# GpSimd's product with C waits for the first drive of the next group instead of the second

**Trace summary.** One profiled execution on the slowest core, in us unless ns is written; L12 is line 12 of the kernel. 1 busy time (PEld: TensorE's weight loads), 2 busy tenths in 40 slices (PEclk: granted clock), 3 DMA queues, 4 the chain that ended last, 5 costly groups with the idle time before them and its releaser, 6 DMA issues. The chain is left out here.

```text
span 1376.5 us, 19796 instructions
## 1 busy us (share of the span) xinstructions
PE 1149.6 (84%) x5740; PEld 872.3 (63%) x5740; DVE 1292.9 (94%) x1664; ACT 983.4 (71%) x1810; POOL 971.5 (71%) x511
## 2 busy tenths in 40 slices
PE   2927999799997989799789969799888988896875
PEld 2604665466665767587667757677667766685763
DVE  7599999989999999999999999999999999999991
ACT  1526566356564889888788878888898888886870
POOL 0204789889875577776878768787777768876884
PEclk9958999899999999999899999999999999898998
DMA  9794546666564577677677667778676767767751
GB/s 336 277 409 175 162 154 216 235 206 187 178 215 139 197 193 224 209 224 188 189 209 225 204 178 216 204 209 213 195 219 204 223 170 225 205 197 196 208 166 16
DMA packets 124490, 281.91 MB, mean 205 GB/s; under 512 B 16912, under 2 KB 66208, under 8 KB 124256
## 3 DMA queue, kind: packets, MB, share of 16 engines
q1 hardware_dynamic: 94240, 231.63, 52.6%
q0 software_dynamic: 29280, 45.88, 14.2%
q10 hardware_dynamic: 864, 3.15, 0.6%
HBM read 222.69 MB, written 61.57 MB: 207 GB/s over the span
## 5 line engine op out<-in xcount | busy, mean ns | idle before, releaser
L1054 POOL TENSOR_TENSOR scanbuf<-scanbuf,spreadbuf 128x1024 f32<-128x1024 f32 x256 | 643.1, 2517 | 239.9 <-DVE y L1136 233.5
L1146 DVE TENSOR_TENSOR_SCAN scanbuf<-scanbuf,state,y 128x512 f32<-128x512 f32 x384 | 468.3, 1258 | 0.0
L830 ACT ACTIVATE scanbuf<-region,am 128x512 f32<-128x512 f32 x512 | 340.2, 715 | 107.9 <-DVE scanbuf L1146 61.3
L1136 DVE TENSOR_TENSOR y<-region,spreadbuf 128x512 f32<-128x512 f32 x512 | 380.1, 785 | 0.0
L638 PE MATMUL y<-ident,scanbuf 128*128 128x128 f32 x2048 | 282.5, 283 | 88.1 <-POOL scanbuf L1054 87.6
L638 PEld LDWEIGHTS y<-ident,scanbuf 128*128 128x128 f32 x2048 | 243.6, 146 | 138.0 <-POOL scanbuf L1054 114.1
L597 PE MATMUL fh<-moebuf,wp 128*128 128x256 f32 x992 | 252.2, 400 | 26.9 <-ACT moebuf L842 23.9
L1065 POOL DMA_INDIRECT out<-moebuf,iy x124 | 230.0, 1855 | 59.7 <-DMA out<-xa 26.1
L597 PEld LDWEIGHTS fh<-moebuf,wp 128*128 128x128 f32 x992 | 191.5, 200 | 78.5 <-ACT moebuf L842 33.3
L1146 DVE TENSOR_TENSOR_SCAN scanbuf<-scanbuf,y 128x512 f32<-128x512 f32 x128 | 148.4, 1197 | 0.3 <-ACT scanbuf L830 0.3
L1043 POOL DMA_INDIRECT slot_inputs<-moebuf,slot x96 | 111.9, 1166 | 22.8 <-issue 22.8
(11 more groups left out here) (136 smaller groups left out, 1423.8 us busy)
## 6 DMA issues: line engine op xcount, KB each, us to landing
spreadbuf<-bc_rows SPq DMA_DIRECT2D x256, 512.0 KB, 4.7
wp<-in_packs SPq DMA_DIRECT2D x62, 514.0 KB, 5.5
moebuf<-slot_inputs SPq DMA_DIRECT2D x62, 258.0 KB, 5.2
wp<-in_packs SPq DMA_DIRECT2D x62, 257.0 KB, 4.9
slot_inputs<-gatedbuf POOLq DMA_DIRECT2D x17, 903.0 KB, 23.3
region<-in_x SPq DMA_DIRECT2D x4, 1024.0 KB, 9.5
xn_rows<-region SPq DMA_DIRECT2D x8, 512.0 KB, 5.1
xa<-in_x SPq DMA_DIRECT2D x8, 512.0 KB, 6.7
```

The source lines that it names most:

```text
L830: e = sa.activation(dA[q % DAR][:, i, :], delta[:, d, :], ACT.Exp, scale=am[:, at:at + 1])
L1054: gp.tensor_tensor(hC[q % 3], h[q % 3], Cb[k % 2], ALU.mult).then_inc(s_hC, 1)
L1136: dv.tensor_tensor(dBu[i][:, :], du[:, d, :], Bb[k % 2][:, i, :], ALU.mult).then_inc(s_dBu, 1)
L1146: dv.tensor_tensor_scan(h[q % 3][:, i, :], dA[q % DAR][:, i, :], dBu[i][:, :], 0.0 if first else state[:, at:at + 1], ALU.mult, ALU.add).t ...
```

**Starting point.**

| | before |
|---|---|
| time, median of 3 | 1377.06 us |
| the profiled execution's own time | 1378.49 us |
| its span | 1376.5 us |
| VectorE (DVE) busy | 1292.9 us (94%) |
| TensorE (PE) busy | 1149.6 us (84%) |
| ScalarE (ACT) busy | 983.4 us (71%) |
| GpSimd (POOL) busy | 971.5 us (71%) |
| busy of the 512 drives (L1136), mean of one | 380.1 us, 785 ns |
| busy of the 256 products with C (L1054), mean of one | 643.1 us, 2517 ns |

**Reference program.**

```python
deltaA = exp(einsum('bld,dn->bldn', delta, A))
dBu = delta[..., None] * Bm[:, :, None, :] * u[..., None]
def step(state, inp):
    dA_t, dBu_t, C_t = inp
    state = dA_t * state + dBu_t
    y_t = einsum('bdn,bn->bd', state, C_t)
    return state, y_t
```

**Patch.** One number: in `read_out`, the product of group q now waits until the first drive of group q+1 is done, where it waited for the second. The drives' order, the scans' waits and all else stay.

```diff
             def read_out(q):
...
                 at_least(gp, s_ns, q - 2)
                 if q + 1 < NQ:
-                    gp.wait_ge(s_dBu, 2 * q + 4)
+                    gp.wait_ge(s_dBu, 2 * q + 3)
                 gp.tensor_tensor(hC[q % 3], h[q % 3], Cb[k % 2], ALU.mult).then_inc(s_hC, 1)
```

**Outcome.** The kernel now needs 1.0% more time.

The changed kernel is slower: 1391.48 us (median of 4 runs, 1389.96 to 1394.3) against 1378.01 us (4 runs, 1376.5 to 1379.13), a ratio of 1.0101 with a 95% interval of 1.0081 to 1.0121. The forecast was 1905 us.

A forecast was written before the change was run, and what follows sets the result against it. The prediction took VectorE to bound the kernel and summed 1377 us before, plus 637 us for stopped second drives, minus 110 us of stalls coming back, to about 1905 us; the range, 1366 to 1940 us, held both branches.

The forecast's parts named there:

- That VectorE's length decides: VectorE hardly ever idles while GpSimd waits for its drives, so what counts is whether VectorE's instructions get longer.
- a drive was stopped for the whole product: In nearly every group the early product halts VectorE's second drive, which takes 3.1 us instead of 0.6.
- The term of 637 us: Time added by stopped second drives on VectorE: 2.5 us more for each of 255 groups.
- the other branch of the prediction: Second drive keeps the port, product begins 0.1 to 0.2 us earlier, instruction behind scans freed: about 1370 us; faster: chance 0.25.
- The 110 us that the sum took off again: VectorE stalls from late products going away: 0.1 us on each of 512 drives, 50 us, and as much again elsewhere.

**Why the prediction was wrong.**

**The cause of the 13.5 us.** GpSimd's product with C was released by the first instead of the second of VectorE's two drives (the products du*B), and ended about 0.33 us earlier against the two scans that VectorE runs over it. The indirect DMA behind it on GpSimd then began just as VectorE entered an unbroken chain of instructions with two SBUF inputs. In most of the long cases it waited for the end of the chain: it took 3.30 us instead of 1.93 in the stretch shown, and over the trace 33 of the 124 took over 2.3 us, where 2 did before. The next product was late by as much and held VectorE's next such instruction for about 1.45 us (in that stretch 2.12 us instead of the 0.68 of an undisturbed one); such holds of over 1 us rose from 22 to 46. Three runs show it; each ratio is to the kernel before, timed beside them at 1378.2 to 1378.5 us. With the second drive put back only in the groups that such a DMA follows, the kernel took 1376.66 us, 0.9983 of before; with the first drive only in those groups it took 1400.05 us, 1.0165 of before; and with a copy from PSUM of 0.39 us in front of the chain the long DMAs fell from 33 to 2 and the kernel with the first drive took 1385.91 us, less than the changed kernel's 1391.48 us although the 120 copies gave VectorE about 38 us more to do (47.5 us by their records, each of which overlaps the one in front by 0.08 us). With the same copy and the second drive it took 1406.95 us: there the later product put the DMA's start behind the copy, at the head of the chain, and 22 DMAs were long.

**That VectorE's length decides: right.** It stayed busy 95% of the span, and its 20.7 us more, less 8.1 us that it idled less, are the 12.6 us of the span.

**The step that failed: "a drive was stopped for the whole product", expected "of nearly every group".** The prediction took one row in which a product's record began 0.31 us into a drive and the drive stood still, and carried it over to a product released by a semaphore. The runs showed the opposite: of the changed kernel's products, 92 begin inside the second drive after an idle GpSimd, those drives took 0.68 to 0.70 us, all undisturbed, and the products took 2.64 us in the median instead of 2.36. The term of 637 us was nothing.

The row was of another case. Its product took 2.95 us, which is not the usual time as the prediction had it (2.37 us), and it came straight behind an indirect DMA whose record had 0.57 us still to run (803.48 + 1.85 = 805.33, the product's record from 804.76). In GpSimd's timeline of the kernel before, that indirect DMA is

```profile
803.48 1.85 POOL L1065 DMA_INDIRECT out<-moebuf,iy  x1 [0.17 <-issue]
```

Above all, that product no longer waited for any drive: GpSimd was more than a group late, the drive that the product was tied to by its count had ended 5.4 us before (799.38, the row below), and the drive that stood still belonged to the group after.

```profile
798.09 1.29 DVE L1136 TENSOR_TENSOR y<-region,spreadbuf 128x512 f32<-128x512 f32 x2
```

Five drives stood still in this way in the kernel before and five in the changed one (3.6 to 4.1 us each), and every time the drive that the product was tied to had been done for 2.9 us or more. An indirect DMA in front is not enough: in the changed kernel 38 products began inside a second drive straight behind one, in 16 of them with over 0.5 us of the DMA's record still to run, and all 38 drives took 0.68 to 0.69 us. One of the 16, from the changed kernel's timelines, has the same DMA and product as above, and the pair of drives took its usual 1.29 us:

```profile
727.98 1.85 POOL L1065 DMA_INDIRECT out<-moebuf,iy  x1 [0.17 <-issue]
728.30 1.29 DVE L1136 TENSOR_TENSOR y<-region,spreadbuf 128x512 f32<-128x512 f32 x2
729.28 2.95 POOL L1054 TENSOR_TENSOR scanbuf<-scanbuf,spreadbuf 128x1024 f32<-128x1024 f32 x1
```

So in the row that the prediction used the product seems to have claimed the port (the access to SBUF that VectorE's instructions with two SBUF inputs and GpSimd's take by turns in these rows) from the queue, before the drive's turn and before its own record began; when exactly, the rows do not show. The Trainium skill, page "SBUF — State Buffer", section "Who interferes with whom", says that a VectorE instruction with two SBUF inputs contends with a GpSimd instruction that reads SBUF, that the shared pair is an exclusive lock, and that issue order decides who blocks. The 92 products agree: the drive was issued first, kept its time, and they took 0.28 us longer. That page would have told for the other branch of the prediction.

The 110 us that the sum took off again were mis-sized as well. The drives did exceed their undisturbed time by 50.5 us in the kernel before, but not by 0.1 us each: 46.3 us of it lay in 36 drives held for over 0.35 us, and those holds did not go; they became more. What came back were 14.3 us of small stalls.

**The other branch, 1370 us, had this part right and stopped one instruction short.** It said that the drive keeps the port, the product begins at its end, 0.1 to 0.2 us earlier than before the change (it ended 0.33 us earlier), and the instruction behind the scans is freed. All of that happened: the stalls of under 0.35 us on VectorE's short instructions fell from 18.0 to 3.7 us, and the casts from a busy 23.5 us to 13.5 us. It did not ask what GpSimd does with the time it wins. It starts its next instruction earlier, into another part of VectorE's stream, and that cost 36.0 us of stalls of over 0.35 us (from 68.2 to 104.2 us).

**The range.** It ran from one branch to the other, 1366 to 1940 us, and does hold the time, though neither branch is where the time came out. Its width was a lack of knowledge on one question, who wins the port, and said nothing of the mechanism that moved the time.

**What stays open.** Why a DMA gets the port at the first boundary between two of VectorE's instructions in some cases and only at the chain's end in others. In the stretch before the change it ended 1.46 us after the first instruction of the chain (908.87 to 910.33), in the one after, 1.47 us after the last. In the kernel before VectorE had itself just been waiting for the product to give the port back, and in the changed one it had not; this fits most cases, but about ten scatters of the changed kernel that began at the chain's head took only 2.1 us, so it is not the whole rule. A run in which the DMA also waited for the cast behind the scans was meant to move its start by 0.2 us; it moved it by 0.83 us, took 1409.99 us, and did not answer the question.

**What to carry to other kernels.**

Where VectorE and GpSimd share a port, follow the released instruction to the one behind it on its own queue: a wait that looks too late may be placing the next instruction, here an indirect DMA, at a harmless point of the other engine's stream. Here the earlier release had its long DMAs taken away by a break in that stream, an instruction that reads PSUM at the point where the DMA starts; but the break takes VectorE's time as well, and no form of the first drive was clearly faster than the kernel before (1385.91 us with the break, 1376.66 us with the second drive kept where a DMA follows, against 1378). And compare like with like in the trace: an instruction that is late and waits only in its queue is not the same case as one that a semaphore releases, and the start of a record behind an unfinished one on the same queue need not be the moment at which that instruction takes its resource.

**What the runs showed of the hardware.**

An indirect DMA issued by GpSimd waits for VectorE's instructions with two SBUF inputs, even for drives that write to PSUM. With a PSUM copy running it took 1.57 to 1.61 us; against a chain it took up to 3.9 us in the changed kernel, and 31 of its 33 long ones ended 1.44 to 1.47 us after the chain's last such instruction. Short ones fit too: 97 of that kernel's 124 ended 1.43 to 1.48 us after an instruction of this kind. In these last 1.45 us it need not hold VectorE up: in the stretch of the kernel before (908.87 to 910.33), the two drives that ran in them took their usual time, 1.29 us together. The Trainium skill, page "SBUF — State Buffer", section "Who interferes with whom", says that a probe showed `tensor_copy` stalling a DMA of GpSimd's and `tensor_tensor` not, and infers as the reason that `tensor_tensor` takes only the read side of the shared pair. Here the drives are `tensor_tensor` in fp32 and do stall it, so the measurement decides. A DMA that takes its row numbers from SBUF also reads there, which may be the difference; no run here separated it.

With the added wait for a small cast of VectorE's, GpSimd's DMA began 0.83 us after the cast's end, where a drive's semaphore let a product begin 0.14 to 0.48 us after the drive's end, mostly 0.17. The DMA has further waits behind the one for the cast, which may be part of the difference; no run separates them. A wait that is added to shift an instruction slightly has to be measured before it is reasoned with.
